# Second attention: probabilities weigh the shared latents, then a head's value matrix multiplies the result

### What is the reference?

```python
compressed = hidden_states @ kv_a_proj_w.T            # 448 x (128 + 64)
kv = rmsnorm(compressed[..., :128], kv_a_ln_w) @ kv_b_proj_w.T
kv = kv.reshape(b, s, 16, 128 + 128)                  # per head: keys, values
k_pass, v = kv[..., :128], kv[..., 128:]
...
probs = softmax(where(causal, q @ k.T * scaling, -1e9))   # 7 tokens of a clip
out = probs @ v                                       # per head, 448 x 128
return out.reshape(b, s, 16 * 128) @ o_proj_w.T
```

### Which lines change?

In the second attention heads 0 to 14 no longer make values. The probabilities weigh the latents themselves (turned once into rows, four transposes and one copy ahead of the heads), ScalarE copies the result, and one product with the head's value matrix, placed between the second and third query product two heads later, gives what the projection reads. The projection moves from behind the scores to ahead of the weighing, and its last product waits for the copies of queries and keys and for the probabilities. Head 15 keeps the old order, in `last_latent_head`. A separate transfer brings each value matrix. At both attentions' ends the transposes of the heads' sum alternate with the last projections; in the last feed-forward some work is put elsewhere and the closing products start the banks. The first attention's heads keep their order.

```diff
+        weighed_lat = hT[0]
+        lat_rows = vv[1]
+        wv1 = [vv[0][:, s, :] for s in range(2)]
...
             def loads1(j, s, u):
                 if not first(j):
-                    sp.wait_ge(A[1]["v_done"], j - 1)
+                    sp.wait_ge(A[1]["k_done"], j - 1)
...
                     out_load(1, wo1, j - 1, 1 - s)
+                    sp.dma_start(wv1[1 - s], wq1[j - 1, :, 640:768]).then_inc(wv1_in[1 - s], 16)
...
+            def latent_z(j, s):
+                act.wait_ge(A[1]["z_done"], j + 1)
+                nc.scalar.activation(zs[s][:], bv[:, 0:NT], ACT.Copy).then_inc(A[1]["z_used"], 1)
...
+                    if n == 1:
+                        if not first(j, 2):
+                            latent_z(j - 2, s)
+                        queries_out(n, j)
                     act.wait_ge(a["k_done"], j + 1)
                     nc.scalar.activation(later(dense(kT)), packed(bk), ACT.Copy).then_inc(a["k_used"], 1)
-                    act.wait_ge(a["v_done"], j + 1)
-                    nc.scalar.activation(vv[s][:], bv[:, :].rearrange("p (t c) -> p t c", t=TILES),
-                                         ACT.Copy).then_inc(a["v_used"], 1)
-                    if not first(j):
+                    if n == 1 and not first(j):
                         act.wait_ge(a["pv_done"], j)
                         for h in range(2):
-                            nc.scalar.activation(z_rows(1 - s, h, ALL_TILES), z_half(z_bank(h, 0, False), ALL_TILES),
+                            nc.scalar.activation(half_of(weighed_lat, h, ALL_TILES), z_half((bq, bk)[h], ALL_TILES),
+                                                 ACT.Copy).then_inc(lat_used, 1)
+                    if at(j, HEADS - 1) and n == 1:
+                        latent_z(j - 1, 1 - s)
...
+            act.wait_ge(lat_rows_turned, 1)
+            nc.scalar.activation(lat_rows[:], bs[:, :].rearrange("p (t c) -> p t c", t=TILES),
+                                 ACT.Copy).then_inc(lat_rows_ready, 1)
             over_blocks(act, HEADS, head(1))
...
             keep_hidden(3)
-            weights_up(HEADS - 1, 1)
             for j in range(NB1):
                 mlp1(j, j % 2)
+                if j == 0:
+                    weights_up(HEADS - 1, 1)
...
+            def weigh_latents(j):
+                for t in range(TILES):
+                    for h in range(2):
+                        for c in range(2):
+                            last = mm((bq, bk)[h][half_rows(c), t * HT:(t + 1) * HT],
+                                      lat_rows[half_rows(h), t, half_rows(c)], smT[half_rows(h), t, 0:HT],
+                                      start=True, stop=True)
+                last.then_inc(A[1]["pv_done"], 1)
+            def values_of_latents(j, s, u):
+                pe.wait_ge(lat_used, 2 * j + 2)
+                pe.wait_ge(wv1_in[s], 16 * (u + 1))
+                mm(bv[:, 0:NT], wv1[s], weighed_lat[:], start=True, stop=True).then_inc(A[1]["z_done"], 1)
+            def head1(j, s, u):
+                a, w = A[1], wring[s]
+                pe.wait_ge(a[f"w_in{s}"], 16 * (u + 1))
+                if not first(j) and s == 0:
+                    if not first(j, 3):
+                        pe.wait_ge(a["z_used"], j - 2)
+                    pe.wait_ge(wrope_in, 16 * (u + 1))
+                    rotary(ALL_TILES).then_inc(rope_done, 1)
+                if not first(j):
+                    if not first(j, 2):
+                        pe.wait_ge(lat_used, 2 * j - 3)
+                    pe.wait_ge(a["q_used"], j)
+                    for k in range(KD):
+                        if k == KD // 2 and not first(j, 2):
+                            if s == 0:
+                                pe.wait_ge(rope_used, u + 1)
+                            if not first(j, 3):
+                                pe.wait_ge(a["z_used"], j - 2)
+                            values_of_latents(j - 2, s, u - 1)
+                        last = query_part(1, w, ALL_TILES, k)
+                    last.then_inc(a["q_done"], 1)
+                if first(j):
+                    pe.wait_ge(kr_ready, 2)
+                else:
+                    pe.wait_ge(a["k_used"], j)
+                mm(bk[:, 0:NL], w[:, 512:640], lat_step, start=True, stop=True).then_inc(a["k_done"], 1)
+                def copied():
+                    pe.wait_ge(a["q_used"], j + 1)
+                    pe.wait_ge(a["k_used"], j + 1)
                     if not first(j):
                         pe.wait_ge(a["pt_ready"], j)
+                if not first(j, 2):
+                    project(1, j - 2, s, u - 1, copied)
+                else:
+                    copied()
+                if not first(j):
+                    weigh_latents(j - 1)
+                if first(j):
+                    pe.wait_ge(lat_rows_ready, 1)
+                    pe.wait_ge(rope_used, 1)
+                scores(1, s).then_inc(a["s_done"], 1)
+            def last_latent_head():
+                a = A[1]
+                pe.wait_ge(lat_used, 2 * HEADS - 2)
+                pe.wait_ge(a["z_used"], HEADS - 2)
+                values_of_latents(HEADS - 2, 0, HEADS // 2 - 1)
+                for t in range(TILES):
+                    last = mm(bq[:, t * DH:(t + 1) * DH], latT[:, slots(t)], wring[1][:, 640:768],
+                              start=True, stop=True)
+                last.then_inc(a["v_done"], 1)
...
                 heads_back(n, 0)
-                heads_back(n, 1)
                 for t in range(TILES):
                     project_last(n, t)
-                    if t < 2:
-                        heads_back(n, t + 2)
+                    if t < TILES - 1:
+                        heads_back(n, t + 1)
...
             pe.wait_ge(latT_ready, 1)
+            for t in range(TILES):
+                last = nc.tensor.transpose(bs[:, t * P:(t + 1) * P], latT[:, slots(t)], ident[:])
+            last.then_inc(lat_rows_turned, 1)
...
-            keep_warm(bank[0], 9)
+            keep_warm(bank[0], 4)
+            pe.wait_ge(w_last_ready, 1)
             pe.wait_ge(M[1]["h_ready"], NB1)
-            for o in LAST_ORDER:
-                pe.wait_ge(y_added[o], NB1)
-                for t in range(TILES):
-                    turn(bank[t][0:TT, o * P:(o + 1) * P], yT[:, o, tok(t)], o == LAST_ORDER[0], P)
-            pe.wait_ge(w_last_ready, 1)
+            def last_product(t):
+                mm(bank[t][0:TT, :], hT[(NB1 - 1) % 2][:, tok(t)], w_last, start=True, stop=False)
+            def sums_back(t):
+                for o in LAST_ORDER:
+                    if t == 0:
+                        pe.wait_ge(y_added[o], NB1)
+                    last = mm(bank[t][0:TT, o * P:(o + 1) * P], yT[:, o, tok(t)], ident[:], is_transpose=True,
+                              start=False, stop=(o == LAST_ORDER[-1]))
+                last.then_inc(y_turned, 1)
+            last_product(0)
+            last_product(1)
             for t in range(TILES):
-                mm(bank[t][0:TT, :], hT[(NB1 - 1) % 2][:, tok(t)], w_last, start=False,
-                   stop=True).then_inc(y_turned, 1)
+                sums_back(t)
+                if t + 2 < TILES:
+                    last_product(t + 2)
```

More of the change, by code:

```diff
@@ L246, in audio_tower @@
             A.append({k: sem(f"{k}{n}") for k in (
-                "q_done", "k_done", "v_done", "s_done", "pv_done", "o_done",
+                "q_done", "k_done", "v_done", "s_done", "pv_done", "o_done", "z_done",
                 "heads_summed", "heads_taken", "q_used", "k_used", "v_used", "z_used",
@@ L251, in audio_tower @@
                 A[n][f"w_in{s}"], A[n][f"wo_in{s}"] = sem(f"w_in{n}{s}"), sem(f"wo_in{n}{s}")
+        lat_used, lat_rows_turned, lat_rows_ready = sem("lat_used"), sem("lat_rows_turned"), sem("lat_rows_ready")
+        wv1_in = [sem(f"wv1_in{s}") for s in range(2)]
         wf_in = [sem(f"wf_in{s}") for s in range(2)]
@@ L324, in z_half, with half_of @@
             return b[:, tiles.start * HT:tiles.stop * HT].rearrange("p (t c) -> p t c", c=HT)
-        def z_rows(s, h, tiles):
-            return zs[s][:, tiles.start * TT:tiles.stop * TT].rearrange("p (t h c) -> p h t c", h=2, c=HT)[:, h]
+        def half_of(x, h, tiles):
+            return x[:, tiles.start * TT:tiles.stop * TT].rearrange("p (t h c) -> p h t c", h=2, c=HT)[:, h]
         def block_keys(h, t=0):
@@ L362, in audio_tower, with z_copies @@
         ALL_TILES = slice(0, TILES)
+        def z_copies(n, j):
+            return 2 * j + 2 if n == 0 else j + 1
         def only(t):
@@ L457, in loads1 @@
                     sp.dma_start(wd[s][n * WORDS:(n + 1) * WORDS, :], words[j]).then_inc(words_in[s], 16)
+                if at(j, 1):
+                    sp.wait_ge(latT_ready, 1)
                 if not first(j):
                     out_load(1, wo1, j - 1, 1 - s)
+                    sp.dma_start(wv1[1 - s], wq1[j - 1, :, 640:768]).then_inc(wv1_in[1 - s], 16)
             over_blocks(sp, HEADS, loads1, lead=4)
```

(106 more changed lines are left out.)

### Where does the old version spend its time?

One profiled execution on the slowest core, in us unless ns is written; L12 is line 12 of the kernel. 1 busy time (PEld: TensorE's weight loads), 2 busy tenths in 40 slices (PEclk: granted clock), 3 DMA queues, 4 the chain that ended last, 5 costly groups with the idle time before them and its releaser, 6 DMA issues. The chain is left out here.

```text
span 598.9 us, 13521 instructions
## 1 busy us (share of the span) xinstructions
PE 583.4 (97%) x5031; PEld 415.9 (69%) x5031; DVE 462.9 (77%) x849; ACT 274.5 (46%) x493; POOL 213.9 (36%) x178
## 2 busy tenths in 40 slices
PE   8999999999999999999999999999999999989996
PEld 4457776667776666678888887666666666658884
DVE  4987998989999999477655656868676868689985
ACT  2245454455444455464333324432433333567772
POOL 3220455544455544438644421000000000037994
PEclk9999999999999999999999999999999999999999
DMA  8931776567665564000410004335444443000001
GB/s 264 358 112 33 262 293 234 202 241 268 248 244 210 210 232 156 19 1 0 135 34 0 1 1 124 109 108 159 116 117 141 145 128 94 25 1 1 2 1 61
DMA packets 26271, 76.22 MB, mean 127 GB/s; under 512 B 7056, under 2 KB 7184, under 8 KB 26240
## 3 DMA queue, kind: packets, MB, share of 16 engines
q1 hardware_dynamic: 26240, 75.82, 38.0%
HBM read 74.79 MB, written 1.02 MB: 127 GB/s over the span
## 5 line engine op out<-in xcount | busy, mean ns | idle before, releaser
L515 POOL TENSOR_TENSOR rstd<-mv,half 112x1 f32<-112x1 f32 x32 | 19.3, 604 | 218.0 <-DVE mv L890 206.7
L1403 PE MATMUL bank<-xT,wring 128*128 128x384 f32 (+1 forms) x304 | 91.0, 442 | 1.5 <-DMA wring<-wqkv 0.9
L535 POOL TENSOR_TENSOR regB<-regB 128x1536 bf16<-128x1536 bf16 (+1 forms) x18 | 49.9, 2773 | 112.3 <-DVE regB L1011 112.3
L1403 PEld LDWEIGHTS bank<-xT,wring 128*128 128x128 f32 x304 | 52.9, 190 | 35.3 <-issue 7.4
L1415 PEld LDWEIGHTS bank<-wring,xT 128*128 128x128 f32 x512 | 59.8, 192 | 4.6 <-issue 0.5
L1415 PE MATMUL bank<-wring,xT 128*128 128x128 f32 x512 | 60.6, 275 | 0.3 <-ACT kT L711 0.3
L1368 PE MATMUL acc<-zT,woring 128*128 128x448 f32 x128 | 52.2, 550 | 0.0
L536 POOL TENSOR_TENSOR regA<-regB 128x1536 bf16 (+2 forms) x18 | 50.8, 2822 | 2.8 <-POOL regB L535 2.2
L721 ACT ACTIVATE sm<-sm 128x28 f32<-128x28 f32 x32 | 7.2, 226 | 91.0 <-DVE sm L969 91.0
L1368 PE MATMUL acc<-hT,woring 128*128 128x448 f32 x112 | 45.8, 552 | 0.0
L1409 PE MATMUL bank<-x_step,wring 128*128 128x384 f32 x128 | 43.9, 486 | 0.0
(11 more groups left out here) (197 smaller groups left out, 1253.4 us busy)
## 6 DMA issues: line engine op xcount, KB each, us to landing
wring<-wqkv SPq DMA_DIRECT2D x16, 768.0 KB, 6.1
regB<-wf SPq DMA_DIRECT2D x16, 768.0 KB, 7.5
wg<-wg SPq DMA_DIRECT2D x16, 768.0 KB, 8.9
regB<-words SPq DMA_DIRECT2D x128, 66.0 KB, 2.3
woring<-wo SPq DMA_DIRECT2D x32, 256.0 KB, 2.9
wring<-wq SPq DMA_DIRECT2D x16, 384.0 KB, 3.3
krT<-scales SPq DMA_DIRECT2D x16, 192.0 KB, 3.4
regB<-scales SPq DMA_DIRECT2D x16, 192.0 KB, 3.5
```

What stands on the lines that cost most here:

```text
L515: nc.gpsimd.tensor_tensor(rstd[:, t:t + 1], mv[:, t, 1:2], half[:, 0:1], ALU.pow).then_inc(rstd_ready, 1)
L535: link(nc.gpsimd.tensor_tensor(qr[:, cc], absw[s][:, cc], qd[:, cc], ALU.add))
L1403: last = mm(packed(bq, tiles), w[:, k * P:(k + 1) * P], later((spread, dense)[n](xT[:, k, :], tiles)), start=(k == 0), stop=(k == KD - 1))
```

### How long did it take before?

| what | us |
|---|---|
| median of 3 runs (lowest to highest) | 603.56 (602.56 to 603.65) |
| the profiled execution's own time | 600.85 |
| its span in the trace | 598.9 |
| busy over the span: TensorE / VectorE / ScalarE / GpSimd | 583.4 / 462.9 / 274.5 / 213.9 |
| busy from 400 to 500 us, inside the second attention: TensorE / VectorE / ScalarE | 99.95 / 73.47 / 36.26 |
| busy from 515 to 599 us, its end and the last feed-forward: TensorE / VectorE / ScalarE | 75.88 / 66.60 / 54.87 |

### Did it help?

The kernel now needs 0.6% less time.

The changed kernel took 598.39 us, the median of five runs (597.8 to 599.86), against 602.87 us before in the same comparison (five runs): ratio 0.994, 95% interval 0.992 to 0.996. So it is faster by 2 to 5 us, and the forecast of 597.8 us with its range held.

A forecast was written before the change was run, and what follows sets the result against it. TensorE, busy 99.95 of 100 us, was taken to bound the second attention, so only removed TensorE time or a new wait could count. Gains of 4.5 + 0.7 + 0.6 = 5.8 us gave 597.8 us, range 595.8 to 600.2.

The forecast's parts named there:

- Four value products as 1.22 us of work: Second attention, per head: four 128-column value products cost 1.22 us of TensorE work, replaced by one 448-column product of 0.78 us.
- No new wait in the steady loop: Second attention's steady heads: the first latent copy, 0.3 us, fits narrowly behind 0.85 us of scores; the projection covers the softmax.
- The feared late copy of the weighted latents: Rival, second attention: late copies cost 0.5 us in 14 heads, near 604.5 us; within 0.2% 0.03, slower 0.03.
- its 4.5: Whole second attention: gain of about 4.5 us, from 6.2 - 2.0 + 0.5 - 0.2.
- the forecast 0.44 us: Steady head of the second attention: saving from one wide value product in place of four, 0.44 us.
- the prediction's 14 heads: Second attention, heads 2 to 15: 14 savings of 0.44 us, 6.2 us in all.
- The price at the attention's end: Second attention's end: head 15's ordinary values, 1.22 us, and head 14's product behind the loop, 0.78 us, cost 2.0 us.
- Heads 0 and 1: Second attention's start: head 1 gains 0.5 us despite the exposed key copy; head 0 loses 0.2 us to the latents' copy.
- The ends: Closing products partly ahead of the transposes gain 0.7 us; weights moved behind the first block and interleaved heads gain 0.6 us.

### Why the prediction came out, and where its sum was wrong

The main cause: most of what the second attention gained came from the order, and hardly anything from the new algebra. The order took a wait of about 0.24 us out of a head, and the loop's jump, which it left uncovered, took about 1.7 us back in all. With the projection moved ahead of the weighing, and the waits for the copied queries and keys moved with it from ahead of the last value product to ahead of the last projection product, the old values and ends kept, the kernel took 601.19 us against 602.55 us before (ratio 0.9972, 0.9957 to 0.9988), and the attention was 1.67 us shorter; with the new algebra in that order and the old ends the ratio was also 0.9972, and the attention 1.79 us shorter. Up to the span's end, where the run with the order alone waited 0.43 us for the copied sum of the heads, the two gained 1.1 and 1.5 us. The other part of the gain is the ends, about 1.2 us: the whole change has ratio 0.994 to 0.9947.

**Four value products as 1.22 us of work: this step failed.** The prediction took the 1.22 us from the values to the weighing as the price of four 128-column products, since TensorE was busy all the time and a head therefore cost what it executed. About a quarter of a microsecond of it was a wait. TensorE's weight loads before, in one head (start, length, idle before):

```profile
387.09 0.96 PEld L1473 LDWEIGHTS bank<-wring,latT 128*128 128x128 f32 x6
388.22 0.30 PEld L1473 LDWEIGHTS bank<-wring,latT 128*128 128x128 f32 x2 [0.17 <-issue]
```

Six of eight loads follow each other, then the loads pause, and the last two start at 388.22 us, 0.11 us after ScalarE's copy of the keys ended (387.62 + 0.49 = 388.11 us). In the program the last value product stood behind the waits for the copied queries and keys. The matmul row shows one busy stretch of 1.30 us over that wait, and TensorE counted as busy 99.95 of 100 us. The same four products in the changed kernel's last head, with no wait in between, show what they cost:

```profile
514.73 1.05 PE L1585 MATMUL bank<-wring,latT 128*128 128x128 f32 x8
515.62 0.55 PE L1415 MATMUL acc<-zT,woring 128*128 128x448 f32 x1
```

0.89 us. So the wide product at 0.75 us saves 0.14 us a head, not 0.44; putting four narrow products in its place, with all else kept, lengthened the attention by 2.1 us, 0.14 us for each of 15 heads.

Not all of the 0.33 us between 1.22 and 0.89 is the wait, because other work follows: the weighing in one case, the projection in the other. The first two heads have no projection yet, so there the weighing or the scores follow in both orders. In the kernel before, head 0's value products stood 1.23 us ahead of its scores (364.35 to 365.58). With only the order changed it was 0.99 us (364.27 to 365.26), and 0.99 us again in head 1, without a pause among the loads:

```profile
369.35 1.05 PE L1478 MATMUL bank<-wring,latT 128*128 128x128 f32 x8
369.55 0.49 ACT L711 ACTIVATE kT<-bank 128x384 f32<-128x384 f32 x1 [0.15 <-PE bank L1465]
...
370.34 0.69 PE L1356 MATMUL bank<-smT,vv 64*64 64x56 f32 x32
```

So the wait is worth about 0.24 us. In those two heads it went although no projection stood in between: there it was enough that the waits for the copies stood behind all four value products and no longer ahead of the last. Whether moving these waits alone, with the projection left behind the scores, would bring the whole gain was not run. With the new algebra, as four narrow products, put back into the old order the last product stood behind the waits again and an odd head took 8.89 us, against 8.71 us with the same four products in the new order.

The Trainium skill (Perfetto Trace Analysis, Identifying the Most-Contended Engine) says that matmul busy time does not show how close TensorE is to its limit, and to judge by the achieved arithmetic rate and the busy share of the weight loads. This trace agrees: 99.95% busy held a wait in each head, and the loads were busy 62.94 of 100 us before and 57.02 after.

**No new wait in the steady loop: right about the copies, wrong about the loop.** The feared late copy of the weighted latents cost nothing that shows as idle; an odd head fell from 8.95 to 8.57 us. But even heads, which open a round of TensorE's loop, stayed at 11.52 us, since 0.34 us of idle came before their rotary product. Before, the projection's long products stood ahead of the loop's jump and covered it; now 64 short score products did. With the loop cut between the projection and the weighing instead, the gaps went, an even head took 11.15 us and the kernel 597.50 us against 599.57 us beside it. The prediction had no term for this: four whole gaps and part of a fifth, about 1.7 us of its 4.5.

The Trainium skill (Advanced Engine Details and Errata, Control Flow Timing) gives about 51 ns for an unconditional branch and 108 ns for a compare and branch. The gap measured here, 0.34 us, is longer than both together; what else it holds is not shown.

**What the order gave back.** Behind score products the first query product also starts more slowly: four of them take 2.69 us to the keys with only the order changed, 2.58 us before. So an odd head gained 0.24 us by the order (8.95 to 8.71) and 0.14 us by the wide product (to 8.57). Together that is 0.38 us, near the forecast 0.44 us by luck: most of it came from a wait that the prediction did not see. Even heads gained nothing, because of the loop's jump. Thirteen heads between two equal points, from the weighing in head 2's turn to that in head 15's (379.69 to 511.48 before, 383.68 to 512.28 after), gained 3.2 us; the prediction's 14 heads were to gain 6.2 us.

**The price at the attention's end: right in sum, not in its parts.** Head 15's ordinary values and head 14's late product were put at 2.0 us, 1.22 and 0.78 us. From the last weighing but one to the last it took 6.45 us, against 7.60 less the 3.10 us of the projection that moved away: 1.95 us more. In it the values took 0.89 us and the late product 0.83 us (513.90 to 514.73), behind 0.16 us of idle that the prediction did not have.

**Heads 0 and 1: a gain of 0.3 us was forecast, a loss of 0.05 us came** (8.86 to 8.91 us up to the first weighing), with TensorE idle 1.2 and 0.6 us for the copied keys. Head 1 gained 0.55 us from scores to weighing (5.44 to 4.89 us), where 0.5 us was forecast. Head 0 lost 0.6 us up to its scores (3.42 to 4.02 us), where 0.2 us was: the four transposes of the latents alone took 0.44 us (365.17 to 365.61), and the prediction had no term for them. With only the order changed the stretch up to the first weighing took 8.26 us. Against that run the algebra saves 2.35 us from the first weighing to the last but one (142.09 to 139.74 us), and pays 1.55 us at the close (6.45 against 4.90) and 0.65 us at the opening: 0.15 us is left.

**The ends: right in sum.** 0.7 us was forecast from the closing products, and 0.6 us from the weights scaled behind the first block and the alternating transposes. From the first warming product to the last square it was 6.52 us after (585.54 to 592.06), 7.33 us before (586.23 to 593.56): 0.8 us. From the last weighing to the first warming product it was 66.81 against 67.15 us: 0.3 us, half of the 0.6.

Together the attention gained 1.8 us where 4.5 us were forecast, and the ends 1.15 us where 1.3 us were. The forecast time still came out, and that was in good part luck. The forecast took 5.8 us off a median of 603.56 us, while later medians of the kernel before were 602.87, 602.47 and 602.55 us; from 602.5 us the same sum would have given 596.7 us, below every run of the changed kernel. The gain itself was smaller than forecast: the traces account for about 3 us, and the two comparisons measured 4.5 and 2.9 us between medians. What else the first pair of medians holds was not settled. The start of the first attention, in code that the change leaves alone, moved by up to 2.2 us from trace to trace.

### What carries over to other kernels?

Before a group of products is priced by the distance to the next group, look at its weight loads: a pause among them, ending just after another engine's copy, is a wait that the busy row covers, and taking that wait out from among the products may be worth as much as making them cheaper. When long products move away from a loop's end, look at the first instruction of the next round; the jump that they covered may show, and cutting the loop at another place brings it back under cover. And try a change of order without the change of algebra, since two parts that come together may have only one that pays.

### What did the runs show of the hardware that was not expected?

A jump of TensorE's loop cost 0.34 us when only short score products stood ahead of it, and nothing visible behind an output projection of 3.17 us. Four fp32 products of 112 columns with the same weights took 0.87 us, four of 128 columns with different weights 0.89 us, and one of 448 columns 0.75 us; making one product of four saved little here. A row that shows four products as one busy stretch of 1.30 us held about 0.24 us of waiting, of which the weight loads show 0.17 us as a pause.
